# Gated cross attention with routed experts: x centred and turned before its deviation is known, loads joined, output weights folded in two parts, two inverse deviations by logarithm and exponential

### What is the reference?

```python
# x, context: (16, 128, 128); 16 heads of 8; mask over keys
q = layernorm(x) @ Wq.T + bq;  v = context @ Wv.T + bv;  k = context @ Wk.T + bk
scores = where(mask == 0, -1e9, q @ v.T / sqrt(8))        # per head
attn = softmax(scores) @ k                                 # per head
x1 = x + tanh(g_xattn) * (attn @ Wo.T + bo)
h = layernorm(x1)
s = sigmoid(h @ gate.T)               # 8 experts in 2 groups; better group, top 2 by s + bias
w = 2.5 * s[top2] / sum(s[top2])
routed = sum_e w_e * relu(h @ up_e.T)**2 @ down_e.T        # 64 features each
shared = relu(h @ up_s.T)**2 @ down_s.T                    # 256 features
out = x1 + tanh(g_ffn) * (routed + shared)
```

### What was edited?

1. Loads. x and mask of a batch come in one load; context, Wv, Wq and the small columns come in one (`first_w`); eight loads ahead of the output become six. A turned Wo is loaded too.
2. First layer norm. VectorE subtracts the mean alone (`centre_x`), TensorE turns that, and the query projection uses it unscaled. TensorE spreads rstd to a row per query, ScalarE copies it, VectorE multiplies the projection by it, and the bias comes last. The residual is built from the centred x, and the mean comes back as the bias of `copy_x1`. The transpose of plain x and its copy are gone.
3. Inverse deviations. rstd of batch 0 and the second one of batch 1 are made on ScalarE by a logarithm and an exponential; a table that holds both is loaded by hand. The hyperbolic tangent of the gates is made from an exponential and GpSimd operations.
4. Folded weights. Wo times the gate is made by GpSimd from the turned Wo; only Wo times identity-and-gate's other parts is a product (136 columns, not 264). The bias product no longer waits for VectorE.
5. Order. The maxima of batch 1 are turned behind the first sums of batch 0, ahead of the folded products.

```diff
 # SyncE, ScalarE: loads
-            sp.dma_start(x_sb[:, 0, :], x[:, 0, :]).then_inc(s_x[0], 16)
-            sp.dma_start(mask_in[:, :, :], masks[:, :, :]).then_inc(s_masks, 16)
-            sp.dma_start(x_sb[:, 1, :], x[:, 1, :]).then_inc(s_x[1], 16)
+            sp.dma_start(x_mask_sb[:, 0, :], x_mask[:, 0, :]).then_inc(s_x[0], 16)
+            sp.dma_start(x_mask_sb[:, 1, :], x_mask[:, 1, :]).then_inc(s_x[1], 16)
-            act_e.dma_start(ctx_sb[:, :], ctx_w[:, :]).then_inc(s_ctx, 16)
-            act_e.dma_start(q_sb[:, :], q_w[:, :]).then_inc(s_q, 16)
+            act_e.dma_start(first_sb[:, :], first_w[:, :]).then_inc(s_first_in, 16)
             act_e.dma_start(wk_sb[:, :], wk_w[:, :]).then_inc(s_wk, 16)
+            act_e.add_instruction(mybir.InstLoadActFuncSet(act_func_set_id=LN_EXP_SET, name=nc.get_next_instruction_name()))
 # ScalarE
             act_e.activation(table[:, :], nc.const_aps.tensor(1.0, [P, 1], F32), ACT.Exp).then_inc(s_table, 1)
-            copy_xT(0)
-            act_e.wait_ge(s_q, 16)
+            act_e.wait_ge(s_mv, 1)
+            act_e.wait_ge(s_ln_eps, 1)
+            act_e.activation(log_var[:, :], mean_var[:, 0, 1:2], ACT.Ln, bias=ln_eps[:, :]).then_inc(s_log_var, 1)
+            act_e.wait_ge(s_log_var, 1)
+            act_e.activation(rstd[:, 0:1], log_var[:, :], ACT.Exp, scale=-0.5).then_inc(s_rstd[0], 1)
+            copy_xcT(0)
+            copy_rstd(0)
...
-            copy_xT(1)
+            copy_xcT(1)
+            copy_rstd(1)
             seed_mask_T(0, 0)
-            copy_xnT(1)
             act_e.wait_ge(s_k_ps, 1)
             act_e.wait_ge(s_zero_keys, 1)
             copy_keys(0)
             copy_keys(1)
             act_e.activation(neg_gate, gate_ps, ACT.Copy, scale=-1.0).then_inc(s_gate, 1)
-            copy_qT(1)
+            act_e.wait_ge(s_q_scaled, 2)
+            act_e.activation(qT[:, 1, :], q_scaled[:, 1, :], ACT.Identity, bias=first_c("bq")).then_inc(s_qT, 1)
             seed_mask_T(0, 1)
             seed_mask_T(0, 2)
-            act_e.activation(tanh_g[:, :], q_c("gates"), ACT.Tanh).then_inc(s_tanh, 1)
...
             square(0, 0)
+            act_e.wait_ge(s_mv2, 2)
+            act_e.activation(log_var2[:, :], mean_var2[:, 1, 1:2], ACT.Ln, bias=ln_eps[:, :]).then_inc(s_log_var2, 1)
+            act_e.wait_ge(s_log_var2, 1)
+            act_e.activation(rstd2[:, 1:2], log_var2[:, :], ACT.Exp, scale=-0.5).then_inc(s_rstd2[1], 1)
             router_exp(1)
 # TensorE
             keep_busy(WARM_UP)
+            pe.wait_ge(s_first_in, 16)
+            project_values(0)
+            project_values(1)
+            keep_busy(1)
             pe.wait_ge(s_ident, 1)
             turn_x(0)
-            keep_busy(1)
-            pe.wait_ge(s_ctx, 16)
-            project_values(0)
-            project_values(1)
-            turn_normed(0)
             pe.wait_ge(s_ident16, 1)
             pe.wait_ge(s_mask[0], 1)
             put_mask(0, 0)
+            spread_rstd(0)
             put_mask(0, 1)
...
+            pe.wait_ge(s_mask[1], 1)
+            pe.wait_ge(s_vT0, 1)
+            put_mask(1, 3)
+            turn_x(1)
             pe.wait_ge(s_vT1, 1)
-            turn_x(1)
...
+            spread_rstd(1)
             project_queries(1)
+            pe.wait_ge(s_rstd_row, 2)
+            put_mask(1, 0)
             pe.wait_ge(s_keys, 2)
             pe.wait_ge(s_gate, 1)
             put_mask(1, 2)
+            pe.wait_ge(s_q_scaled, 2)
+            put_mask(1, 1)
+            pe.wait_ge(s_v_only1, 1)
             pe.wait_ge(s_qT, 2)
-            put_mask(1, 0)
...
             sum_over_keys(0, 0)
+            transpose_max(1)
             pe.wait_ge(s_probs, 2)
-            pe.matmul(wall_ps, wo_c("wo"), frame[:, :], start=True, stop=True).then_inc(s_wall_ps, 1)
+            pe.wait_ge(s_woT, 1)
+            pe.matmul(bo_ps, wall[:, 0:P], first_c("bk"), start=True, stop=True)
+            pe.matmul(wall_ps, wo_c("wo"), frame[:, P:], start=True, stop=True).then_inc(s_wall_ps, 1)
             sum_over_keys(0, 1)
-            transpose_max(1)
-            sum_over_keys(0, 2)
-            pe.wait_ge(s_wall, 1)
-            pe.matmul(bo_ps, wall[:, P:2 * P], q_c("bk"), start=True, stop=True).then_inc(s_bo_ps, 1)
             pe.wait_ge(s_maxT[1], 1)
             put_mask_T(1, SEEDED)
+            sum_over_keys(0, 2)
             sum_over_keys(0, 3)
 # TensorE, VectorE: new functions
+            def spread_rstd(j):
+                pe.wait_ge(s_rstd[j], 1)
+                if j > 0:
+                    pe.wait_ge(s_rstd_row, j)
+                pe.matmul(rstd_ps, rstd[:, j:j + 1].to_broadcast([P, P]), ident, start=True, stop=True).then_inc(s_rstd_ps, 1)
+            def scale_queries(j):
+                dve.wait_ge(s_q_ps, j + 1)
+                dve.wait_ge(s_rstd_row, j + 1)
+                dve.tensor_tensor(q_scaled[:, j, :], q_ps, rstd_row[:, j, :], ALU.mult).then_inc(s_q_scaled, 1)
 # VectorE
+            scale_queries(0)
+            dve.wait_ge(s_q_scaled, 1)
+            dve.tensor_scalar(qT[:, 0, :], q_scaled[:, 0, :], first_c("bq"), None, ALU.add).then_inc(s_qT, 1)
+            statistics(1)
+            centre_x(1)
             convert_mask(1)
-            statistics(1)
-            for g in range(GROUPS):
-                maxima(0, g)
+            maxima(0, 0)
+            maxima(0, 1)
+            scale_queries(1)
+            maxima(0, 2)
+            maxima(0, 3)
```

More of the change, by code:

```diff
@@ L39 @@
 TOP_K = 2
+LN_EXP_SET = 6
 SEEDED = GROUPS - 1
@@ L54, in columns, with build @@
     return cols, at
[L57 to L63, removed]
+FIRST_COLS, FIRST_WIDTH = columns((
+    ("ctx", LOCAL * P), ("wv", P), ("wq", P), ("bq", 1), ("bv", 1), ("bk", 1), ("bo", 1), ("gates", 2),
+    ("head_scale", IN_GROUP), ("head_rows", IN_GROUP), ("pad", 2)))
+WO_COLS, WO_WIDTH = columns((("wo", P), ("woT", P), ("gate", EXPERTS), ("gate_b", EXPERTS)))
+def build(nc, x_mask, first_w, wk_w, wo_w, up_w, down_w, out):
     ctx = ExitStack()
@@ L83, in build @@
         minus_one = sb("minus_one", [P, 1])
+        ln_eps = sb("ln_eps", [P, 1])
+        log_var = sb("log_var", [P, 1])
+        log_var2 = sb("log_var2", [P, 1])
         zeros = sb("zeros", [P, P])
@@ L88, in build @@
         head_rows = sb("head_rows16", [P, IN_GROUP], BF16)
-        tanh_g = sb("tanh_g", [P, 2])
+        tanh_g, exp_2g, exp_2g_one, exp_2g_inv = (sb(n, [P, 2]) for n in ("tanh_g", "exp_2g", "exp_2g_one", "exp_2g_inv"))
         stat = sb("stat", [P, LOCAL, 6])
@@ L142, in bank, with x_in, mask_in, first_c @@
             return ps[:, n * BANK + a:n * BANK + a + w]
[L144 to L148, removed]
+        def x_in(j):
+            return x_mask_sb[:, j, 0:P].bitcast(F32)
+        def mask_in(j):
+            return x_mask_sb[:, j, P:2 * P]
+        def first_c(name):
+            return first_sb[:, FIRST_COLS[name][0]:FIRST_COLS[name][1]]
         def wo_c(name):
             return wo_sb[:, WO_COLS[name][0]:WO_COLS[name][1]]
-        centre = frame[:, 0:P]
-        ident = frame[:, P:2 * P]
-        neg_gate = frame[:, 2 * P:2 * P + EXPERTS]
+        ident = frame[:, 0:P]
+        neg_gate = frame[:, P:NAT]
+        centre = frame[:, NAT:NAT + P]
         k_ps = bank(6, 0, LOCAL * P)
         gate_ps = bank(6, LOCAL * P, EXPERTS)
[L159 to L163, removed]
+        wall_ps = bank(1, 0, NAT)
+        bo_ps = bank(1, NAT, 1)
+        xcT_ps = bank(5, 0, P)
+        rstd_ps = bank(4, 0, P)
+        q_ps = bank(5, P, P)
         def v_ps(j):
             return bank(7 - j, 0, P)
-        xnT_ps = bank(5, 0, P)
-        qT_ps = bank(4, 0, P)
         def first(j, g):
@@ L202, in build @@
         s_x = [sem(f"s_x{j}_in") for j in range(LOCAL)]
-        s_ctx, s_wk, s_q, s_masks, s_wo, s_up_in, s_down_in = (
-            sem(f"s_{n}_in") for n in ("ctx", "wk", "q", "masks", "wo", "up", "down"))
+        s_first_in, s_wk, s_wo, s_up_in, s_down_in = (
+            sem(f"s_{n}_in") for n in ("first", "wk", "wo", "up", "down"))
         s_out = [sem(f"s_out{j}") for j in range(LOCAL)]
         (s_power, s_minus_one, s_zeros, s_ident, s_ident16, s_centre, s_zero_keys, s_zero_max, s_ones, s_lowest, s_table, s_tanh,
+         s_ln_eps, s_log_var, s_log_var2, s_exp_2g, s_exp_2g_one, s_exp_2g_inv,
@@ L207, in build @@
          s_head_rows) = (
             sem(f"s_{n}") for n in ("power", "minus_one", "zeros", "ident", "ident16", "centre", "zero_keys", "zero_max", "ones",
[L209 to L212, removed]
+                                    "lowest", "table", "tanh", "ln_eps", "log_var", "log_var2", "exp_2g",
@@ L213, in build @@
+                                    "exp_2g_one", "exp_2g_inv", "head_rows"))
+        (s_stat, s_mv, s_ve, s_xcT_ps, s_xcT, s_rstd_ps, s_rstd_row, s_q_ps, s_q_scaled, s_qT, s_q_only, s_seed, s_seed_dve) = (
+            sem(f"s_{n}") for n in ("stat", "mv", "ve", "xcT_ps", "xcT", "rstd_ps", "rstd_row", "q_ps", "q_scaled", "qT", "q_only", "seed",
```

(85 more changed lines are left out.)

90 lines of the change are left out of this document (41 added, 49 removed).

### Where does the old version spend its time?

How to read it: one execution, slowest core, us unless ns; L and a number is a source line. 1 busy time by engine, 2 the same in 40 slices (tenths; PEclk the granted TensorE clock), 3 DMA queues, 4 the chain that set the end, 5 groups by cost and what they waited for, 6 DMA issues and landing times.

```text
span 36.3 us, 821 instructions; the slowest of 8 cores (36.0 to 36.5 us)
## 1 busy us (share of the span) xinstructions
PE 28.5 (78%) x299; PEld 18.1 (50%) x299; DVE 22.1 (61%) x78; ACT 16.2 (45%) x41; POOL 10.8 (30%) x26
## 2 busy tenths in 40 slices
PE   1999989894957959849947999999993499989200
PEld 1331854313832315344714649897791499769000
DVE  0881469919982059950194390908998798978300
ACT  0069324603576937799100009960078909900000
POOL 4400257469901900000000910080003880082000
PEclk9999999999999999999999999999999999999995
DMA  0049920049900000000000000000000000000220
GB/s 0 0 149 363 158 41 29 0 95 372 375 24 0 0 0 0 0 0 18 0 0 0 0 0 0 0 18 0 9 0 0 0 0 0 0 0 0 72 64 8
DMA packets 1587, 1.63 MB, mean 45 GB/s; under 512 B 176, under 2 KB 1328, under 8 KB 1584
## 3 DMA queue, kind: packets, MB, share of 16 engines
q1 hardware_dynamic: 1152, 1.25, 12.2%
q10 hardware_dynamic: 432, 0.34, 2.8%
HBM read 1.46 MB, written 0.13 MB: 44 GB/s over the span
## 4 chain that ended last, share of the span: by engine, by line
PE 45%; DVE 22%; ACT 9%; DMA 7%; issue 6%; POOL 3%; DVEq 0%; POOLq 0%
DMA x_sb<-x 7%; PE ps L431 6%; PE ps L441 6%; PE ps L426 5%; PE ps L500 3%; PE ps L463 3%; DVE act_w L698 3%; DVE inv L641 2%; PE ps L479 2%; DVE ps L748 2%; PE ps L423 2%; PE ps L468 2%; PE ps L568 2%; PE ps L436 2%; ACT probsT L336 2%
## 5 line engine op out<-in xcount | busy, mean ns | idle before, releaser
L626 DVE TENSOR_REDUCE neg_max<-ps 128x4 f32<-128x512 f32 x8 | 5.0, 682 | 2.7 <-PE ps L431 2.7
L336 ACT ACTIVATE probsT<-ps 128x512 f32<-128x512 f32 x8 | 4.1, 604 | 4.7 <-PE ps L448 4.7
L507 PE MATMUL ps<-const-bfloat16-1.0 128*128 128x512 bf16 x7 | 3.4, 625 | 0.8 <-PEq L849 0.8
L463 PE MATMUL ps<-probsT,keys 128*32 128x128 f32 x64 | 3.3, 280 | 0.7 <-ACT probsT L336 0.7
L468 PE MATMUL ps<-probsT,ones_pad 128*32 128x128 f32 x64 | 3.2, 273 | 0.0
L484 PE MATMUL ps<-x1cT,up_sb 128*128 128x128 f32 x24 | 3.2, 275 | 0.0
L426 PE MATMUL ps<-ident,mask_add 128*128 128x512 bf16 x8 | 2.7, 380 | 0.6 <-ACT xnT L315 0.4
L320 ACT ACTIVATE ps<-mask_add 128x512 f32<-128x512 bf16 x5 | 2.9, 600 | 0.5 <-DVE neg_max L626 0.5
L354 ACT ACTIVATE relu<-ps 128x512 f32<-128x512 f32 (+1 forms) x4 | 1.9, 490 | 2.8 <-PE ps L484 2.8
L300 POOL TENSOR_SCALAR xbT<-xT,bo_all 128x256 f32<-128x256 f32 x1 | 0.9, 949 | 7.3 <-DVE bo_all L754 7.3
L484 PEld LDWEIGHTS ps<-x1cT,up_sb 128*128 128x128 f32 x24 | 3.0, 194 | 0.0
(11 more groups left out here) (107 smaller groups left out, 53.7 us busy)
## 6 DMA issues: line engine op xcount, KB each, us to landing
up_sb<-up_w SPq DMA_DIRECT2D x1, 384.0 KB, 3.5
down_sb<-down_w SPq DMA_DIRECT2D x1, 384.0 KB, 4.1
ctx_sb<-ctx_w ACTq DMA_DIRECT2D x1, 192.0 KB, 3.0
x_sb<-x SPq DMA_DIRECT2D x2, 64.0 KB, 3.6
mask_in<-masks SPq DMA_DIRECT2D x1, 128.0 KB, 3.3
out<-x SPq DMA_DIRECT2D x2, 64.0 KB, 1.6
q_sb<-q_w ACTq DMA_DIRECT2D x1, 72.0 KB, 3.5
wo_sb<-wo_w SPq DMA_DIRECT2D x1, 72.0 KB, 4.3
```

The lines of the kernel that those rows point to most:

```text
L336: act_e.activation(probsT[:, j, g, :, :].rearrange("p i q -> p (i q)"), second(j, g), ACT.Exp)\
L463: pe.matmul(ps[i * QUAD:(i + 1) * QUAD, at:at + P], keys[:, j, tile:tile + QUAD], probsT[:, j, g, i, :], start=(g == 0), stop=False, tile_ ...
L507: pe.matmul(bank(3), nc.const_aps.tensor(1.0, [P, P], BF16), nc.const_aps.tensor(1.0, [P, BANK], BF16), start=True, stop=True)
L626: dve.tensor_reduce(neg_max[:, j, g * IN_GROUP:(g + 1) * IN_GROUP], first(j, g).rearrange("p (i k) -> p i k", k=P), AX.X, ALU.max, negate= ...
```

### How fast was the old version?

| what | us |
|---|---|
| three runs, median (lowest to highest) | 38.63 (38.55 to 40.37) |
| the profiled execution, its own time | 38.45 |
| its span, first to last instruction | 36.5 |
| TensorE / VectorE / ScalarE / GpSimd busy in the page's execution | 28.5 / 22.1 / 16.2 / 10.8 |
| two key copies on ScalarE from 10.52, the gate copy from 10.83 | 0.44, 0.20 |
| turned second maxima in PSUM by 18.11; VectorE's copy from 18.15; its seed of a bank from 18.29 to 18.97 | |
| square of batch 0 on ScalarE | 28.03 to 28.65 |
| second rstd of batch 1 on GpSimd | 27.92 to 28.49 |
| granted TensorE clock, mean over the span, per core | 0.989 to 1.000 |

### What was predicted before the run?

Nothing saturates (TensorE 78% busy); hand-overs between TensorE, ScalarE and VectorE set the end. +0.4 - 0.95 + 0.45 = -0.1 us gave 38.5 us, 8 in 10 between 37.8 and 39.1.

### Faster or slower?

Run time went up by 2.5%.

The changed kernel took 40.11 us, median of four executions (39.48 to 40.33), beside 39.36 us for the kernel before on the same chip (38.55 to 40.37, four executions). The ratio is 1.0253, 95% interval 1.0185 to 1.0321: 2.5% slower, where 38.5 us and no difference was forecast; that it is slower is clear, that it is so by more than 2% is not. Ratios, savings and the measured ranges of the experiments are over undisturbed executions alone: 39.48 and 39.89 us for the changed kernel, 38.48 to 39.14 for the kernel before, four of ten (all ten: 38.22 to 39.41) for the loads split again, and only one of four, 37.18, for the fourth experiment, which so has no interval.

The account below looks back on a forecast made before the run.

Parts of the forecast that it names:

- 0.4 us lost up to the scores of batch 1: Front and middle together: the scores of batch 1 start 0.4 us later.
- 0.95 us won at the second maxima: TensorE's wait until 19.42 us for folded weights: earlier turn, narrower product and unwaited bias product give 0.95 us back.
- 0.45 us lost in the tail: Batch 1 router exponential: a one-column logarithm and exponential directly ahead, 0.20 us each plus hand-overs, make it 0.45 us later.
- the front: Start to first scores: values wait for one load with the query weights, then TensorE's serial work; scores 0.3 us later.
- a load 0.6 us late: Strongest way to slower: the single load lands 0.6 us later than taken, all reaching the end, 39.1 us.
- the spread row and the serial order: Front: behind the load TensorE does filler, turn of x, two masks, spread and projection in order; scores 0.3 us later.
- The middle: ScalarE's spread-row copy ahead of mask seed, keys, gate and second qT; batch 1 scores 0.4 us later, front included.
- 1.8 us: Middle: the spread comes about 1.8 us behind batch 0's scores, so qT of batch 1 ends later than 11.7.
- The mask matmul that was to be saved behind qT: Middle: one mask matmul that stood behind qT of batch 1 is gone; no size of its own given.

Follow-up runs that it names:

- the fourth experiment: The kernel before with only the folded weights in two parts and the second maxima turned sooner; 37.18 us.

### Why was the prediction wrong?

It said 38.5 us, no difference, from three terms: 0.4 us lost up to the scores of batch 1, 0.95 us won at the second maxima, 0.45 us lost in the tail. The kernel took 40.11 us and was 2.5% slower than before by the ratio. The step that failed is the front, "the first scores 0.3 us later": the first scores of batch 0 start at 9.76 us and not at 7.22, 2.54 us later. The main cause is the joined first load, in two ways: TensorE started on it 1.04 us later, and the longer pause ahead of it put off TensorE's full clock to about 8.6 us. With the loads split again, and nothing else altered, the kernel took 38.2 to 38.6 us and not 39.5 to 39.9, and so came out 0.7% faster than the kernel before (interval 0.2 to 1.2%).

**The front was mis-sized, in three pieces.**

1. The load. With 0.3 us for the whole front, the prediction left little for the start of the values (the first projection), though it now waits for 264 KB, query weights included, where it was 192 KB; a load 0.6 us late was named only as the way to slower. It landed for a start at 5.12 us, 1.04 us later than the 4.08 of before. It also spread: over the eight cores of the profile the values start from 3.91 to 5.12 us, before from 3.82 to 4.23, and the slowest core sets the time.
2. TensorE's clock, which the prediction put at nothing. Both kernels start at 1.2 GHz: their six fillers take 2.72 us, 0.43 us from start to start for 512 columns. Before, TensorE then worked nearly without a break, and in all eight cores it went at 2.4 GHz by about 6 us. In the changed kernel's slowest core it stood still for 1.64 us ahead of the load and went on at 1.2 GHz: 512 columns took 0.43 us each and not 0.21, until about 8.6 us. The granted clock in the profile's windows reads 1.00 for those stretches in both kernels; only the time from start to start shows the level. With ten fillers and not six, and the load as late (values at 5.09 us), the full clock came at about 6.2 us, the scores followed the values after 3.90 us and not 4.64 in the slowest core, and the kernel took 38.7 to 39.2 us. The Trainium skill, TensorE: Matmul & The Clock Gate, in Part 1 on the clock gate, says that the array runs at 1.2 or 2.4 GHz by how busy it has lately been, and that the moment of the switch varies from run to run; the trace agrees, with a switch at times between about 5.7 and 10 us in the eight cores of the changed kernel's profile.
3. VectorE beside GpSimd. The last step ahead of the scores, the bias added by VectorE on 128 columns, took 0.57 us in the slowest core and up to 0.98 in others, and ended each time within 0.1 us of the end of GpSimd's 1.04 us multiplication of the values. With that multiplication put later it took 0.28 us, and the kernel 37.8 to 38.3 us with ten fillers, 0.9 us less than with ten fillers alone. The kernel before had ScalarE do this step (0.37 us). There the same collision lay off the path, where it could have been read: VectorE's mask conversion of batch 1 took 0.91 us beside GpSimd's multiplication, that of batch 0, alone, 0.23.

```profile
5.72 1.04 POOL L289 TENSOR_TENSOR v_only<-vT,q_sb 128x512 f32<-128x512 f32 x1 [0.22 <-ACT vT L369]
...
5.94 0.91 DVE L621 TENSOR_SCALAR mask_add<-mask_in 128x128 bf16<-128x128 int32 x1
```

The Trainium skill, SBUF — State Buffer, under Who interferes with whom, says that the two engines share one pair of ports, that a VectorE `tensor_scalar` can need it if its operands meet certain conditions, and that the second to come is blocked until the first ends; the run agrees, by 0.98 against 0.28 us.

At the full clock and without the collision the new front is the shorter one: 2.60 us from values to scores. Before it was 3.14 in the slowest core, part of it at 1.2 GHz, and 2.86 in the quickest. So the spread row and the serial order, which the prediction watched, are not by themselves what cost the time.

**The middle had the wrong sign.** The prediction let ScalarE's longer queue delay the scores of batch 1 by 0.1 us against those of batch 0. They came 4.37 us behind and not 4.85, 0.48 us sooner. The step it had wrong: before, qT of batch 1 didn't wait for ScalarE's queue at all, since ScalarE was idle for 0.29 us just ahead of it, until TensorE's projection was there, so a longer queue didn't simply add. The spread of the second inverse deviation was through 2.48 us behind the start of batch 0's scores (12.24 - 9.76); the prediction took 1.8 us, which, counted from their end, is 2.9 behind their start. And the bank's seed, keys, gate and qT cost less in a row than their durations add up to, since ScalarE starts one before the last is done (0.59 + 0.43 + 0.19 + 0.42 = 1.63 us, from 12.44 to 13.75 in 1.31). The mask matmul that was to be saved behind qT saved nothing: the scores start 0.38 us behind the end of qT in both kernels, now because two other masks run until then.

**The second maxima and folded weights were right in kind and under-sized.** Forecast 0.95 us, measured 1.30: 5.19 us from the exponentials of batch 0 to those of batch 1, 6.49 before. Besides the wait of 0.74 us for VectorE, the bias product (0.25 us from start to start) and the turn of the maxima (0.16) are gone from the stretch behind the second sums: they now stand ahead of them, where TensorE waited for the second exponentials anyway, for these sums start 1.90 us behind the first exponentials, 1.86 before. The narrower product, 0.48 us and not 0.71, left the room for both. Put alone into the kernel before, this part gave 5.18 us and 37.18 us in all, the best part of the change.

**The tail was right, nearly to the size.** Logarithm and exponential ahead of the router exponential of batch 1 were forecast at 0.45 us, and this stretch grew by 0.48; the logarithm took 0.28 us where 0.20 was put. With GpSimd's power in their place the kernel took 39.1 to 39.5 us, about 0.5 us less.

**The sum.** 2.54 - 0.48 - 1.30 + 0.48 = 1.24 us, and VectorE's last step moved from 34.07 to 35.32. With all four costs out at once (loads split, one filler more, the collision and the tail's two activations gone) the kernel took 37.2 to 37.5 us, 3.6% under the kernel before. The single savings, 1.3, 0.8, 0.9 and 0.5 us, add to more than these 2.4: with the loads split alone, TensorE in the slowest core already hardly paused, had the full clock by its masks, and waited 1.5 us for them. These 37.2 to 37.5 us are also no better than the 37.18 of the kernel before with only the folded weights and the second maxima. So the centred x, the spread row and the other parts of the change bought nothing that was measured, as far as that one execution can say. How much of the load's lateness comes from its size, and how much from the loads beside it, was not tried.

### What carries over to other kernels?

Joining loads saves issues, but gives the first consumer the landing time of the last byte: join what is wanted together, and read the landing time in every core, as the slowest counts. If TensorE must wait near the start, let fillers reach up to the awaited load (ten of them held the values up by 0.9 us in a core whose load came early), and check matmuls from start to start, because a sum of durations read at one clock doesn't hold where a pause puts off the other. Where a step moves from ScalarE to VectorE, look at what GpSimd runs at that moment.

### What was not expected of the hardware?

- The length of the pause ahead of the values didn't tell when the full clock came. Core 0 of the changed kernel paused 0.55 us, its values start at 4.03 us, and it still took 1.84 us for eight score matmuls that take 1.14 at the full clock, which came at about 10 us; core 3 paused 0.42 us and had it at about 5.7. From values to scores core 0 needed 4.64 us, as much as the core that paused 1.64 us:

```profile
4.03 1.22 PE L435 MATMUL ps<-first_sb 128*128 128x128 f32 x4 [0.55 <-DMA first_sb<-first_w]
...
8.67 1.84 PE L453 MATMUL ps<-v_only,qT 32*128 32x512 f32 x8 [0.22 <-DVE qT L767]
```

- The collision eats part of what a higher clock gives, since in these cores VectorE's step ended with GpSimd's, however early it started. In core 3 of the changed kernel the clock rose early and VectorE's addition of the bias took 0.98 us; in core 7 the clock rose late and it took 0.57. From values to scores it was 8.18 - 3.91 = 4.27 us against 4.64.
- The same happens later, in the slowest core of the changed kernel: VectorE's conversion of 128 x 16 maxima took 0.67 us beside a GpSimd multiplication (13.83 to 14.87), and 0.17 us without one. Not every VectorE step is held up: the multiplication of the projection by the spread row, which reads PSUM, took 0.29 us beside GpSimd (8.72 to 9.01) and 0.29 us with GpSimd idle.

```profile
13.83 1.04 POOL L280 TENSOR_TENSOR q_only<-qT,first_sb 128x512 f32<-128x512 f32 x1 [1.86 <-ACT qT L397]
...
14.23 0.67 DVE L665 CAST max<-neg_max 128x16 bf16<-128x16 f32 x1
...
17.80 0.17 DVE L665 CAST max<-neg_max 128x16 bf16<-128x16 f32 x1
```
